# The second products of taps and channels in f16 parts, in a gated convolution kernel

**Profiler page.** The page is one execution under the profiler, slowest core; times in us unless marked ns, Lnnn a source line. Parts: engine busy times, 40 slices in busy tenths (PEclk is TensorE's granted clock), DMA queues, the critical chain, the costliest instruction groups (busy, mean ns, idle before and its releaser), DMA issues.

```text
span 2108.9 us, 44079 instructions
## 1 busy us (share of the span) xinstructions
PE 2061.3 (98%) x18052; PEld 872.0 (41%) x18052; DVE 1805.4 (86%) x1854; ACT 1596.7 (76%) x2128; POOL 699.4 (33%) x519
## 2 busy tenths in 40 slices
PE   3799999999999999999999999999999999999999
PEld 1344444444444444444444444444444444444444
DVE  7999888988889888898888988889888998787787
ACT  3777877777777777877778777877777777777776
POOL 4533333333333333333333333333333333333200
PEclk9899999999999999999999999999999999999999
DMA  3121013110031110211112111130111300111101
GB/s 154 56 85 41 1 41 121 41 41 28 15 120 41 41 41 21 101 41 41 41 41 81 41 41 41 41 112 11 41 41 41 121 19 24 41 41 41 41 1 61
DMA packets 27913, 107.40 MB, mean 51 GB/s; under 512 B 1984, under 2 KB 2624, under 8 KB 27456
## 3 DMA queue, kind: packets, MB, share of 16 engines
q1 hardware_dynamic: 27280, 104.44, 13.2%
q10 hardware_dynamic: 432, 0.14, 0.0%
HBM read 71.01 MB, written 33.55 MB: 50 GB/s over the span
## 4 chain that ended last, share of the span: by engine, by line
PE 96%; DVE 3%; ACT 0%; POOL 0%; DMA 0%; issue 0%; SPq 0%; DVEq 0%; ACTq 0%
PE acc L939 69%; PE yp L958 12%; PE sc L892 6%; PE sc L888 3%; PE yp L979 2%; PE yp L988 2%; PE yp L939 1%; PE yp L969 0%; DVE bnst L652 0%; PE acc L911 0%; DMA xraw<-in_x_dram 0%; POOL xt L327 0%; PE yp L970 0%; DVE ul L753 0%; DVE xt L327 0%
## 5 line engine op out<-in xcount | busy, mean ns | idle before, releaser
L487 ACT ACTIVATE t<-sc,vec 128x512 f32<-128x512 f32 x1152 | 713.7, 658 | 435.8 <-PE sc L892 306.4
L745 DVE SCALAR_TENSOR_TENSOR u<-t,xn 128x1024 f32<-128x1024 f32 x576 | 703.6, 1222 | 251.0 <-ACT t L487 248.8
L939 PE MATMUL acc<-uh,wh 64*128 64x512 f16 (+1 forms) x4504 | 857.2, 377 | 0.0
L939 PE MATMUL acc<-uh,wl 64*128 64x512 f16 (+1 forms) x4504 | 850.8, 374 | 0.0
L939 PE MATMUL acc<-ul,wh 64*128 64x512 f16 (+1 forms) x4504 | 850.8, 374 | 0.0
L753 DVE TENSOR_TENSOR ul<-u,uh 128x1024 f16<-128x1024 f32 x576 | 706.1, 1226 | 0.0
L494 ACT ACTIVATE uh<-u 128x1024 f16<-128x1024 f32 x576 | 608.9, 1057 | 0.4 <-DVE u L745 0.4
L327 POOL TENSOR_TENSOR xt<-xn 128x528 f32<-128x528 f32 (+1 forms) x244 | 328.5, 1347 | 745.0 <-DVE ul L753 546.0
L332 POOL TENSOR_TENSOR xtl<-xt,xth 128x528 f16<-128x528 f32 (+1 forms) x244 | 351.8, 1442 | 497.3 <-DVE ul L753 483.5
L939 PEld LDWEIGHTS acc<-uh,wh 64*128 64x128 f16 x4504 | 219.1, 94 | 402.3 <-PE acc L939 152.8
L939 PEld LDWEIGHTS acc<-uh,wl 64*128 64x128 f16 x4504 | 220.0, 94 | 261.6 <-issue 0.6
(11 more groups left out here) (106 smaller groups left out, 894.0 us busy)
## 6 DMA issues: line engine op xcount, KB each, us to landing
xraw<-in_x_dram SPq DMA_DIRECT2D x32, 1024.0 KB, 9.0
osb<-in_x_dram SPq DMA_DIRECT2D x32, 1024.0 KB, 5.0
out_dram<-osb SPq DMA_DIRECT2D x31, 1024.0 KB, 4.0
wstage<-in_w_out_dram SPq DMA_DIRECT2D x1, 1280.0 KB, 15.6
osb<-in_w_out_dram SPq DMA_DIRECT2D x1, 1024.0 KB, 17.6
out_dram<-osb SPq DMA_DIRECT2D x2, 512.0 KB, 2.8
uh<-in_w_d_dram SPq DMA_DIRECT2D x1, 576.0 KB, 4.1
dsel<-in_delta_dram SPq DMA_DIRECT2D x1, 576.0 KB, 15.4
```

Of the source, the lines that this page charges most:

```text
L487: nc.scalar.activation(t[:, :, h, :], sc[:, h, :].rearrange("p (r c) -> p r c", c=COLS), ACT.Tanh, bias=vec[:, 2 + h:3 + h]).then_inc(t_do ...
L745: nc.vector.scalar_tensor_tensor(out=u[:, l % 2].rearrange("p (r c) -> p r c", c=COLS), in0=t[:].rearrange("p r h c -> p (r h) c"), scalar ...
L939: ins = nc.tensor.matmul(sum_of(n)[:, m, :].rearrange("p (r c) -> p r c", c=COLS)[:, rows], w[part, k, h, m * P:(m + 1) * P], v[part, l % ...
```

**Old kernel.**

| | before |
|---|---|
| time, median of 3 runs | 2110.14 us (2109.93 to 2110.28) |
| profiled execution: its own time, its span | 2110.65 us, 2108.9 us |
| busy: TensorE (PE) | 2061.3 us, 98% |
| busy: VectorE (DVE) | 1805.4 us, 86% |
| busy: ScalarE (ACT) | 1596.7 us, 76% |
| busy: GpSimd (POOL) | 699.4 us, 33% |
| mean granted TensorE clock (share of full) | 0.997 |
| chain that ended last, by engine | PE 96%, DVE 3% |
| of it, by line: outputs L939; row windows L958; scores L892; channel product L888; tap product L988 | 69%; 12%; 6%; 3%; 2% |

**Task.**

```python
x = group_norm(x)                                        # 32 groups, x: (8, 256, 64, 64) f32; the residual adds the raw x
yc = relu(einsum('bnhw,mn->bmhw', x, w_c1) + b_c1)       # 64 channels
c  = einsum('bmhw,nm->bnhw', yc, w_c2) + b_c2            # 256 channels: "channel product"
yd = relu(conv3x3(x, w_d1) + b_d1)                       # 64 channels
d  = einsum('bmhw,km->bkhw', yd, w_d2) + b_d2            # 9 taps: "tap product"
attn = 1 + tanh(d[:, None] + c[:, :, None])              # for each of 256 channels and 9 taps
out = raw_x + einsum('bnkhw,onk->bohw', patches3x3(x) * attn, W)
```

**Change tried.** The tap and channel products take f16 operands in two parts each, high and rest, as three products (high x high, high x rest, rest x high). ScalarE writes each hidden layer twice (f32 and f16), VectorE subtracts to get the rest, and the other half of the channel layer's rows, which ScalarE wrote before, is copied by two DMAs. Scales for the two weights and the hidden rows are worked out at the start (`hidden_scales`, two more maxima). In ScalarE's step 11 `hidden_d` stands ahead of `high`. W's scale is worked out behind the first gate instead of ahead of it. In pairs with statistics the low parts of x for the channel layer are made by GpSimd in quarters, and the statistics are spread otherwise over the steps.

```diff
-STATS = {0: 1, 1: 1, 2: 3, 3: 1, 4: 1, 5: 1, 6: 1, 7: 1, 8: 1, 9: 3, 10: 2}
-CHAN_AT, DEV_AT, EPS_AT, ROOT_AT = 11, 16, 1, 2
+STATS = {0: 1, 1: 1, 2: 3, 3: 1, 4: 1, 6: 1, 7: 1, 8: 1, 9: 6}
+CHAN_AT, DEV_AT, EPS_AT, ROOT_AT = 10, 16, 1, 2
+YD_REST_AT, YC_REST_AT = 11, 14
...
-        yd = sb("yd", [P, N])
-        yc = sb("yc", [P, 2, N])
+        yd = sb("yd", [P, 2, N], F16)
+        yc = sb("yc", [P, 2, 2, N], F16)
...
+            def swap(p):
+                sp.wait_ge(yc_high, p + 1)
+                sp.wait_ge(yc_low, p + 1)
+                for half in range(2):
+                    rows, other = slice(M * half, M * half + M), slice(M - M * half, P - M * half)
+                    sp.dma_start(yc[other, 1], yc[rows, 0]).then_inc(swapped, 16)
...
+            def x_low_quarter(p, q, b, half):
+                pool.wait_ge(xch_done, 2 * p + b + 1)
+                groups = slice(0, BR) if half == 0 else slice(BR, 2 * BR)
+                ins = nc.gpsimd.tensor_tensor(centre(xcl, b)[:, groups], inside(q, b)[:, groups],
+                                              centre(xch, b)[:, groups], ALU.subtract)
...
             def hidden_d(p):
                 act.wait_ge(rows_summed, p + 1)
-                nc.scalar.activation(yd[:], yp[:, 0, :], ACT.Relu, bias=vec[:, 0:1],
-                                     scale=wdescale[:, 0:1]).then_inc(y_done, 1)
+                for out in (hidden(p, 0), yd[:, 0]):
+                    ins = nc.scalar.activation(out, yp[:, 0, :], ACT.Relu, bias=hbias[:, 0:1], scale=hscale[:, 0:1])
+                ins.then_inc(yd_high, 1)
             def hidden_c(p):
                 act.wait_ge(conv_done, p + 1)
-                nc.scalar.activation(yc[:, 0, :], yp[:, 1, :], ACT.Relu, bias=vec[:, 1:2], scale=wdescale[:, 1:2])
-                for half in range(2):
-                    rows, other = slice(M * half, M * half + M), slice(M - M * half, P - M * half)
-                    ins = nc.scalar.activation(yc[other, 1, :], yp[rows, 1, :], ACT.Relu, bias=vec[rows, 1:2],
-                                               scale=wdescale[rows, 1:2])
-                ins.then_inc(y_done, 1)
+                for out in (hidden(p, 1), yc[:, 0, 0]):
+                    ins = nc.scalar.activation(out, yp[:, 1, :], ACT.Relu, bias=hbias[:, 1:2], scale=hscale[:, 1:2])
+                ins.then_inc(yc_high, 1)
...
                 tanh(g, l)
+                if e == HIDDEN_D_AT and not (last and q == PAIRS - 1):
+                    hidden_d(p + 1)
                 if g > 0:
                     high(g - 1, (l - 1) % IMG)
...
+            def yd_rest(p):
+                dve.wait_ge(yd_high, p + 1)
+                nc.vector.tensor_tensor(yd[:, 1], hidden(p, 0), yd[:, 0], ALU.subtract).then_inc(yd_low, 1)
+            def yc_rest(p):
+                dve.wait_ge(yc_high, p + 1)
+                nc.vector.tensor_tensor(yc[:, 0, 1], hidden(p, 1), yc[:, 0, 0], ALU.subtract).then_inc(yc_low, 1)
...
-            weight_max(0)
-            weight_max(1)
+            for n in range(4):
+                weight_max(n)
...
             dve.wait_ge(wscale_done, 1)
+            hidden_scales()
...
             m12_rest(0)
-            weight_max(2)
-            weight_diagonal(diag_w, 2).then_inc(wmax_done, 1)
+            yd_rest(0)
+            yc_rest(0)
+            weight_max(4)
+            weight_diagonal(diag_w, 4).then_inc(wmax_done, 1)
             dve.wait_ge(norm_loaded, 3 * 16)
-            dve.wait_ge(wred_done, 2)
-            weight_scale(2, 1)
-            dve.wait_ge(wscale_done, 2)
...
-                if p == 0 and e < TAPS:
-                    weights_low(e)
+                if p == 0 and e == 0:
+                    dve.wait_ge(wred_done, 2)
+                    weight_scale(4, 1)
+                    dve.wait_ge(wscale_done, 2)
+                if p == 0 and 1 <= e <= TAPS:
+                    weights_low(e - 1)
...
                 if k == 0 and b == 0:
-                    pe.wait_ge(y_done, 2 * p + 2)
+                    pe.wait_ge(yc_low, p + 1)
+                    pe.wait_ge(swapped, 2 * 16 * (p + 1))
...
-                    if k == 0:
-                        nc.tensor.matmul(sc[:, h, :], wc2[rows, :], yc[rows, (b + h) % 2, :], start=True, stop=False,
-                                         skip_group_check=True)
+                if k == 0:
+                    for j in range(3):
+                        for h in range(H):
+                            rows = slice(M * h, M * h + M)
+                            nc.tensor.matmul(sc[:, h, :], wc2[rows, (0, 0, 1)[j], :], yc[rows, (b + h) % 2, (0, 1, 0)[j], :],
+                                             start=(j == 0), stop=False, skip_group_check=True)
...
             def tap_products(p):
-                pe.wait_ge(y_done, 2 * p + 1)
-                nc.tensor.matmul(yp[:, 0, :], wd2[:], yd[:], start=True, stop=True).then_inc(d_done, 1)
+                pe.wait_ge(yd_high, p + 1)
+                pe.wait_ge(yd_low, p + 1)
+                for j in range(3):
+                    ins = nc.tensor.matmul(yp[:, 0, :], wd2[:, (0, 0, 1)[j], :], yd[:, (0, 1, 0)[j], :],
+                                           start=(j == 0), stop=(j == 2))
+                ins.then_inc(d_done, 1)
```

More of the change, by code:

```diff
@@ L49 @@
 M_SCALE = 2.0 ** -15
+D_BIAS, C_BIAS = 2.0 ** -18, 2.0 ** -15
+D_FIT, C_FIT = 2.0 ** -5, 2.0 ** -2
 EPS = 1e-5
@@ L63 @@
 M12_AT, HIDDEN_D_AT, TAP_BIAS_AT, HIDDEN_C_AT = 9, 11, 12, 12
-SPLIT_TAPS_AT = 12
+YD_REST_AT, YC_REST_AT = 11, 14
+SPLIT_TAPS_AT = (12, 13, 14, 15)
 CONV_AT = 5
@@ L68 @@
 ROWS_AT = 3
+ROWS_STATS_AT, X_LOW_AFTER = 0, 5
+ROWS_HIGH_STATS_AT = (6, 9, 10, 15)
 XT_SLOTS = 3
@@ L118, in build @@
         wcl = sb("wcl", [P, H, M], F16)
-        wc2 = sb("wc2", [P, P])
-        wd2 = sb("wd2", [P, P])
+        wc2 = sb("wc2", [P, 2, P], F16)
+        wd2 = sb("wd2", [P, 2, P], F16)
         dsel = sb("dsel", [P, 2, TAPS, P], BF16)
@@ L130, in build @@
         vec = sb("vec", [P, 8])
-        wmax = sb("wmax", [P, 3])
+        wmax = sb("wmax", [P, 5])
         wpart = sb("wpart", [P, 2])
-        wmaxall = sb("wmaxall", [P, 3])
-        wexp = sb("wexp", [P, 3])
-        wtmp = sb("wtmp", [P, 3])
+        wmaxall = sb("wmaxall", [P, 5])
+        wexp = sb("wexp", [P, 5])
+        wtmp = sb("wtmp", [P, 5])
         warm = sb("warm", [P, 1])
-        wscale = sb("wscale", [P, 4])
-        wdescale = sb("wdescale", [P, 3])
+        wscale = sb("wscale", [P, 6])
+        wdescale = sb("wdescale", [P, 5])
+        hfit = sb("hfit", [P, 2])
+        hfactor = sb("hfactor", [P, 2])
+        hscale = sb("hscale", [P, 2])
+        hbias = sb("hbias", [P, 2])
         bnst = sb("bnst", [P, H, CHUNKS // H, 6])
@@ L178, in build, with hidden @@
         ones = spare[:, nD + nC + P:nD + nC + 2 * P]
-        diag = m12[:].rearrange("p a n -> p (a n)").bitcast(F32)[:, 0:2 * P]
+        diag = m12[:].rearrange("p a n -> p (a n)").bitcast(F32)[:, 0:4 * P]
         diag_w = spare2[:, 3 * nR:3 * nR + P]
+        w2raw = [spare[:, nD + nC + (2 + n) * P:nD + nC + (3 + n) * P] for n in range(2)]
+        w2 = (wd2, wc2)
+        def hidden(p, n):
+            return (spare2 if isinstance(p, int) and p == 0 else wstage)[:, n * N:n * N + N]
         def tap_rows(a):
@@ L206, in build @@
         w_loaded = [sem(f"w_loaded{n}") for n in range(3)]
+        w2_loaded = sem("w2_loaded")
         c_loaded = sem("c_loaded")
@@ L216, in build @@
         wd_low = sem("wd_low")
+        hscale_done = sem("hscale_done")
+        w2_high = sem("w2_high")
+        w2_low = sem("w2_low")
         w_high = sem("w_high")
@@ L241, in build @@
         conv_done = sem("conv_done")
-        y_done = sem("y_done")
+        yd_high = sem("yd_high")
+        yd_low = sem("yd_low")
+        yc_high = sem("yc_high")
+        yc_low = sem("yc_low")
+        swapped = sem("swapped")
         d_done = sem("d_done")
@@ L281, in _ @@
             sp.dma_start(wf_c1, w_c1.rearrange("p h m -> p (h m)")).then_inc(w_loaded[1], 16)
+            sp.dma_start(w2raw[0], w_d2).then_inc(w2_loaded, 16)
+            sp.dma_start(w2raw[1], w_c2).then_inc(w2_loaded, 16)
             def load_image(image):
@@ L290, in _ @@
                 sp.dma_start(stage, w_out.rearrange("p k h m -> p (k h m)")[:, cols]).then_inc(w_loaded[2], 16)
-            sp.dma_start(wc2[:], w_c2).then_inc(c_loaded, 16)
-            sp.dma_start(wd2[:], w_d2).then_inc(c_loaded, 16)
             sp.dma_start(dsel[:].rearrange("p b k c -> p (b k c)").bitcast(U16),
@@ L295, in _ @@
             sp.dma_start(rmix[:], row_mix).then_inc(c_loaded, 16)
+            def swap(p):
[4 more added lines that the diff above has]
+                    sp.dma_start(yc[other, 1], yc[rows, 0]).then_inc(swapped, 16)
+            swap(0)
             sp.wait_ge(w_low, TAPS)
@@ L305, in image @@
                 for q in range(PAIRS):
+                    if not (last and q == PAIRS - 1):
+                        swap(PAIRS * i + q + 1)
```

(140 more changed lines are left out.)

**Forecast.** The prediction took TensorE, busy 64.00 of 64 us, as the bound. Channel products save 13 us and tap products 9 us, together 22 us; 2 us are lost at the start, giving 2090 us, range 2081 to 2104.

**Effect.** About level: a run takes 0.2% less time than it did.

The changed kernel takes 2105.94 us (median of 17 runs, 2105.57 to 2107.3) against 2110.14 us before (2109.87 to 2111.89): ratio 0.998, 95% interval 0.9973 to 0.9988. It is faster by 4.2 us, where 20 us were forecast.

The account below looks back on a forecast made before the run.

Parts of the forecast that it names:

- 2 us lost in the start: At the start, added maxima, diagonals, scaling steps and the first hidden rows' split delay the first gate: net 2 us lost.
- What the two products save: On TensorE, f16 products replace f32 channel products (13 us less) and the taps' product (9 us less): together 22 us.
- The step that failed: In the steady pairs, VectorE's two added subtractions, some 1.3 us a pair, fit its slack of about 11 us in 64.
- What was given back: At the start, working out W's scale behind the first gate was to give about 2 us back.
- work without a pause: At the start VectorE was taken to be busy throughout (twelve statistics in 7.21 us), so added work delays the first gate.
- The named way to end slower: TensorE waits 1 us for the taps' second ScalarE pass or DMA copies every pair: 32 us more, about 2122 us; slower 0.08.

**Why the prediction was wrong.**

**The forecast.** 2090 us: 22 us less on TensorE, 2 us lost in the start. Measured: 2105.94 us, 4.2 us less than before instead of 20.

**What the two products save was right.** The channel product went from 0.86 to 0.65 us (0.65 forecast), the tap product from 1.05 to 0.75 us (0.76 forecast). In the distance between the steps that is 0.72 us a pair, 22.3 us in the 31 pairs behind the first.

**The step that failed: "VectorE gets two subtractions of 128x512 a pair, some 1.3 us, against a slack of about 11 us in 64 ... None of that ends last."** It took each instruction at its duration alone, and the slack as a mean over a pair. The main cause of the small gain is an instruction that was not new: the second bf16 cast of the taps' split (the tap product cut in three bf16 parts on VectorE). The subtraction for the channels' rest was put between VectorE's low part (the f16 rest of u) and that cast. The low part releases an instruction on GpSimd (a low part of the next pair's row windows), and the subtraction pushed the cast behind that instruction's start. There the cast takes 1.42 us (30 of 32 times) where it took 0.42 us in every pair before; in the last pair, with GpSimd idle and the same order, it takes 0.42 us. The gate behind it (u = (t + 1) * x), tanh and the next scores hang on each other step by step, and TensorE's outputs stand behind the scores in its program: it waited 0.3 us in step 16 of most pairs, 0.1 us in step 17, and 0.5 us and 0.2 us around each pair with statistics, about 14.6 us of the 22.3 us. The run that shows it: with this one subtraction moved ahead of the low part, and all work kept, the cast took 0.42 us again, none of these waits was left, and the kernel took 2092.78 us. That one place is worth 13.2 us of the 15.8 us by which the forecast was missed.

Its own 0.69 us were not the cause. With the subtraction left out altogether the kernel took 2094.25 us, no less than with it in the other place. With the other new subtraction left out, equally long but three steps earlier, it took 2107.63 us, no less than the changed kernel. So the slack did hold the new work; what it did not hold was one more microsecond at one spot of the chain from gate to tanh to scores.

The Trainium skill, "SBUF — State Buffer", § Who interferes with whom, says that VectorE and GpSimd share one pair of ports, that a cast can take it whole, and that the second one to issue blocks until the first is done. The cast's rows agree: 0.42 us when it starts ahead of GpSimd, 1.41 us when it starts 0.35 us behind it. By that rule the order of the two starts was the thing to check in the diff.

**The start was nearly right in size, not in its parts.** The forecast put 2 us lost there: the added maxima and scaling steps on VectorE and the split of the first hidden rows, less 2 us given back by W's scale behind the first gate. Measured, the 19th step's scores come 3.0 us later (126.44 against 123.47 us). What was given back fits: the first cast of the taps' split begins 5.5 us later (53.59 against 48.13 us), the first gate only 2.8 us (63.03 against 60.20 us). Where the loss arises can be read from the traces; no run took it apart. It is not VectorE's scaling steps: the step that takes the group variance begins 1.0 us earlier than before (23.02 against 24.02 us). But GpSimd's step behind that one starts 0.6 us after its input is ready, behind GpSimd's own scaling of the two weights, and four small steps of VectorE then take 0.86, 0.83, 0.36 and 0.34 us, where each took 0.16 or 0.17 us before. Before, GpSimd was idle by then; now it is making low parts of the layers' weights. So the first normalised rows begin at 27.54 against 25.88 us. The first of the four steps, before:

```profile
25.02 0.16 DVE L680 TENSOR_TENSOR gn<-grs 128x2 f32<-128x2 f32 x1 [0.83 <-POOL grs L396]
```

In the changed kernel, with GpSimd's instruction beside it, and further on the maximum of W ahead of the first cast of the split:

```profile
24.45 1.78 POOL L408 TENSOR_TENSOR wdl<-u,wdh 128x384 f16<-128x384 f32 x2
...
24.52 0.86 DVE L761 TENSOR_TENSOR gn<-grs 128x2 f32<-128x2 f32 x1 [1.34 <-POOL grs L433]
...
50.86 2.81 DVE L677 TENSOR_REDUCE wpart<-wstage 128x1 f32<-128x2560 f32 x1
53.59 0.41 DVE L812 CAST dhi<-dsb 128x512 bf16<-128x512 f32 x1
```

Before, VectorE took this 2.81 us maximum while it had to wait for the tap product anyway (it then stood idle for another 1.58 us, so it did not work without a pause, as the forecast had it). Now the maximum stands behind the two new subtractions, and the split begins where it ends, 1.35 us after its input was ready (52.24 us). The taps' first subtraction took 2.54 us beside GpSimd in the changed kernel. Added to the kernel with the moved subtraction, where it took 1.13 us, a wait that keeps GpSimd away from it won nothing (2093.36 against 2092.78 us), since the next subtraction then took 2.08 us beside the same GpSimd instruction.

**The named way to end slower did not happen.** TensorE was to wait for the taps' second ScalarE pass, or for the copies by DMA. The tap product follows its predecessor in the chain without a wait, and the copies of every pair land at least 2.2 us ahead of the channel product that reads them. With the channels' subtraction left out, but the passes and the copies kept, every wait was gone.

**What to carry to other kernels.**

When an instruction is put into an engine's stream, look at what the instruction ahead of it releases on other engines, and at what now starts behind that release: the neighbour can lose more than the new instruction costs. Here the cast was cheap as the first instruction behind the release (0.42 us) and dear as the second (1.42 us). And a mean slack in busy time need not cover a delay inside a loop that is closed in every step: 8 us in 64 stood free here, and 1 us at one spot still reached TensorE. It is the distance between steps on the bounding engine that tells whether the work fitted.

**What the runs showed of the hardware.**

Not every VectorE instruction lost time beside GpSimd. The gate, which reads tanh's output in PSUM (`t`) and x in SBUF (`xn`), started inside a running GpSimd instruction 389 times in the changed kernel (counted from the two engines' rows), and never took longer than 1.23 us. The low part reads both its inputs (`u`, `uh`) in SBUF:

```profile
L834 DVE SCALAR_TENSOR_TENSOR u<-t,xn x576: 1198/1224/1227, 63.0 to 2091.1; 128x1024 f32<-128x1024 f32 x192
...
L842 DVE TENSOR_TENSOR ul<-u,uh x576: 1206/1215/2894, 66.9 to 2093.4; 128x1024 f16<-128x1024 f32 x192
```

The low part, a plain subtraction, took up to 2.89 us. All 30 low parts that took over 1.3 us had started inside a running GpSimd instruction; of the others none had, but for 12 that started in the last 0.12 us of one. The same page and section of the Trainium skill says that a VectorE instruction with two SBUF inputs contends with a GpSimd instruction that reads SBUF. The low part's rows agree with that, and the gate, with one input in SBUF, is no exception to it. That the inputs' places are the cause was not tested by a run.
